# TensorE multiplies the unit matrix by itself in its short waits at three stage edges

### Which function is being tuned?

```python
x = x + tanh(g_xattn[0]) * L0_xattn(layernorm(x), ctx, ctx, ...)   # 16 heads over 77 context rows
x = x + tanh(g_ffn[0])   * L0_ffn(layernorm(x), ...)               # soft mixture: 256 slots, 16 experts
x = x + tanh(g_xattn[1]) * L1_xattn(layernorm(x), ctx, ...)        # causal self, cross attention, MLP
x = x + tanh(g_ffn[1])   * L1_ffn(layernorm(x), ...)               # top-2 of 8 experts, and a shared MLP
```

### What does the change do?

A helper issues products of the 128x128 unit matrix with itself (f32) into a PSUM bank that no step uses at that time. They are put behind steps of TensorE in the unrolled turns alone: 14 in the first stage's fill, 23 in its drain (blocks 14 and 15), 42 in the third stage's fill (blocks 0 and 1). Three waits of TensorE on semaphores are added with them.

```diff
+def busy(pe, bank, unit, n):
+
+    for _ in range(n):
+        pe.matmul(bank, unit, unit, start=True, stop=True)
...
@@ first stage: queries, scores
                 last.then_inc(q_mm.sem, 1)
+                if isinstance(b, int) and b == 0:
+                    busy(pe, psL[:, 0, 0:P], ident[:], 2)
...
                 last.then_inc(sc_mm.sem, 1)
+                if isinstance(b, int) and b == 0 and u < 2:
+                    busy(pe, psL[:, 0, 0:P], ident[:], 6)
...
+            def busy_late(b, previous, last):
+                if isinstance(b, int) and b >= NB - 2:
+                    busy(pe, psS[:, 0, 0:P], ident[:], last if b == NB - 1 else previous)
...
@@ first stage: turn_xu, logits, turn_logits, turn_comb, turn_disp, slot_inputs
                 turn4(psR, xn).then_inc(xut_mm.sem, 1)
+                busy_late(b, 0, 2)
...
                 last.then_inc(lg_mm.sem, 1)
+                busy_late(b, 0, 3)
...
+                busy_late(b, 0, 2)
...
                 need(pe, ce_done, b)
+                if isinstance(b, int) and b == NB - 2:
+                    need(pe, sub_done, NB - 1)
                 turn4(psR, comb).then_inc(ct_mm.sem, 1)
+                busy_late(b, 5, 5)
...
                 turn4(psR, dispT).then_inc(dt_mm.sem, 1)
+                busy_late(b, 1, 2)
...
                 last.then_inc(sl_mm.sem, 1)
+                busy_late(b, 3, 0)
...
@@ third stage
+            def busy_early(b, *number):
+                if isinstance(b, int) and b < len(number):
+                    busy(pe, psH[:, 0, 0, 0:P], ident[:], number[b])
...
                 turn4(psT, SL[:, :, b, :] if isinstance(b, int) else slT).then_inc(so_mm.sem, 1)
+                busy_early(b, 1, 1)
...
                 last.then_inc(mix_mm.sem, 1)
+                if isinstance(b, int) and b == 0:
+                    busy_early(b, 8)
+                    need(pe, lns["l3"]["mvd"], b)
+                    busy_early(b, 6)
+                    need(pe, lns["l3"]["rss"], b)
+                    busy_early(b, 3)
...
                 turn4(psT, y).then_inc(yt_mm.sem, 1)
+                busy_early(b, 1, 1)
...
                 last.then_inc(sa_mm.sem, 1)
+                busy_early(b, 3)
...
                 mm(psT[:, 0:YW], E[:, 2, :], y[:, 1, :], False, True).then_inc(sao_mm.sem, 1)
+                busy_early(b, 3, 4)
...
                 turn4(psT2, y1).then_inc(y1t_mm.sem, 1)
+                busy_early(b, 1)
...
                 last.then_inc(ca_mm.sem, 1)
+                busy_early(b, 4)
...
                 last.then_inc(pct_mm.sem, 1)
+                busy_early(b, 1)
...
                 last.then_inc(cao_mm.sem, 1)
+                busy_early(b, 5)
```

### Where does the old version spend its time?

The page is one execution under the profiler, slowest core; times in us unless marked ns, Lnnn a source line. Parts: engine busy times, 40 slices in busy tenths (PEclk is TensorE's granted clock), DMA queues, the critical chain, the costliest instruction groups (busy, mean ns, idle before and its releaser), DMA issues.

```text
span 1031.3 us, 22818 instructions
## 1 busy us (share of the span) xinstructions
PE 940.7 (91%) x6365; PEld 798.2 (77%) x6365; DVE 769.5 (75%) x2336; ACT 575.9 (56%) x1344; POOL 398.8 (39%) x571
## 2 busy tenths in 40 slices
PE   4999999999998756999999999997999995999995
PEld 3666666666665434999999999987888884999995
DVE  3677777777775325788888888889878878888884
ACT  1688888888886632344344344443555632666663
POOL 1011111111111001354445345445577651777775
PEclk9999999999999767999999999999999997999998
DMA  7664754755730250001001001100124445777775
GB/s 216 165 156 119 173 134 122 167 136 126 165 100 1 62 174 27 27 28 53 26 26 53 26 26 41 39 7 2 33 77 134 140 138 191 126 125 129 129 128 68
DMA packets 91811, 98.41 MB, mean 95 GB/s; under 512 B 14992, under 2 KB 85472, under 8 KB 91744
## 3 DMA queue, kind: packets, MB, share of 16 engines
q1 hardware_dynamic: 77504, 79.11, 29.4%
q0 software_dynamic: 13680, 17.84, 10.1%
q10 hardware_dynamic: 560, 0.66, 0.2%
HBM read 30.18 MB, written 59.01 MB: 86 GB/s over the span
## 4 chain that ended last, share of the span: by engine, by line
PE 55%; DVE 5%; issue 1%; ACT 1%; POOL 1%; DMA 1%; POOLq 0%; DVEq 0%; ACTq 0%
PE c_out L1351 3%; PE c_turned L1362 3%; PE c_cross L1351 3%; PE c_mlp L1355 3%; PE c_hidden L1355 3%; PE c_hidden L1357 3%; PE c_hidden L1356 3%; PE c_mlp L1356 3%; PE c_mlp L1357 3%; PE m_gate L2175 2%; PE m_gate L2176 2%; PE m_gate L2177 2%; PE c_scores L1351 2%; PE c_turned L1351 1%; PE m_router L2097 1%; PE m_gate L2120 1%
## 5 line engine op out<-in xcount | busy, mean ns | idle before, releaser
L1680 POOL DMA_INDIRECT out<-early_weights,aim x71 | 110.5, 1556 | 57.9 <-DMA out<-early_weights,aim 29.0
L1167 ACT ACTIVATE f_hidden<-c_hidden,f_b 128x256 f32<-128x256 f32 x128 | 53.6, 470 | 66.4 <-PE c_hidden L1357 66.4
L1355 PE MATMUL c_mlp<-f_w_hi,f_hidden_hi 128*128 128x256 f32 x256 | 80.7, 315 | 7.5 <-DVE f_hidden_lo L1285 7.5
L1655 POOL DMA_INDIRECT sorted_rows<-m_z,slot_i x64 | 70.2, 1097 | 36.7 <-DVE slot_i L1882 19.0
L1355 PE MATMUL c_hidden<-y2T_hi,f_w_hi 128*128 128x256 f32 x256 | 77.5, 303 | 0.0
L1357 PE MATMUL c_hidden<-y2T_hi,f_w_lo 128*128 128x256 f32 x256 | 72.6, 284 | 0.0
L1356 PE MATMUL c_hidden<-y2T_lo,f_w_hi 128*128 128x256 f32 x256 | 72.6, 284 | 0.0
L1357 PE MATMUL c_mlp<-f_w_hi,f_hidden_lo 128*128 128x256 f32 x256 | 72.4, 283 | 0.0
L1356 PE MATMUL c_mlp<-f_w_lo,f_hidden_hi 128*128 128x256 f32 x256 | 72.4, 283 | 0.0
L774 PE MATMUL ps_probT<-ident,prob 128*77 128x128 f32 x512 | 68.0, 276 | 3.7 <-ACT prob L505 3.2
L622 DVE TENSOR_REDUCE mx<-ps_scores 128x8 f32<-128x616 f32 x64 | 50.9, 796 | 26.4 <-PE ps_scores L708 26.3
(11 more groups left out here) (349 smaller groups left out, 3094.4 us busy)
## 6 DMA issues: line engine op xcount, KB each, us to landing
sorted_rows<-no_row SPq DMA_DIRECT2D x15, 2340.0 KB, 12.1
m_z<-sorted_rows SPq DMA_DIRECT2D x71, 130.0 KB
early_weights<-expert_chunks SPq DMA_DIRECT2D x8, 640.0 KB, 6.2
combT<-combineT_all SPq DMA_DIRECT2D x16, 256.0 KB, 2.3
slT<-slots_all SPq DMA_DIRECT2D x16, 256.0 KB, 2.5
out<-x_all SPq DMA_DIRECT2D x8, 512.0 KB
x_all<-x SPq DMA_DIRECT2D x15, 256.0 KB, 11.3
f_w_stage<-L_xattn_w SPq DMA_DIRECT2D x4, 512.0 KB, 3.6
```

The lines of the kernel that those rows point to most:

```text
L1167: last = act.activation(hf[:, q % 2, j, :], psH[:, q % 2, j, :], ACT.Relu, bias=fb1[:, c_:c_ + 1])
L1355: pe.matmul(out, lh, rh, start=start, stop=False, skip_group_check=shared)
L1655: pool.indirect_dma_start(out=sorted_rows[:, :], in_=zn[:, b % 3, t, :], in_offset=None, out_offset=bass.IndirectOffsetOnAxis(ap=slot_i[:, ...
L1680: pool.indirect_dma_start(out=self.out[:, :], in_=xo[:, i % XO, :], in_offset=None, compute_op=ALU.add, out_offset=bass.IndirectOffsetOnAx ...
```

### How long did it take before?

| what | value |
|---|---|
| median of three runs | 1037.29 us (1036.86 to 1037.44) |
| profiled execution | 1033.01 us, span 1031.3 us |
| PE busy | 940.7 us, 91% of the span |
| DVE, ACT, POOL busy | 769.5, 575.9, 398.8 us |
| mean granted TensorE clock | 0.963 |
| granted clock in 22 to 24, 24 to 28, 30 to 32 us | 0.66, 0.50, 1.00 |
| granted clock in 330 to 332, 332 to 334, 334 to 346 us | 1.00, 0.81, 0.50 |
| granted clock in 368 to 374, 374 to 376, 376 to 378, 378 to 394 us | 0.50, 0.95, 0.90, 0.50 |
| granted clock in 396 to 400, 402 to 408, 410 to 412 us | 1.00, 0.50, 1.00 |

### What happened to the run time?

The kernel now needs 1.4% less time.

The changed kernel takes 1020.11 us (median of four runs, 1018.67 to 1020.59), the kernel before 1037.07 us beside it (1033.32 to 1037.44): a ratio of 0.9862, with an interval from 0.9827 to 0.9898. The two medians differ by 17.0 us, where 11.4 were forecast; the ratio, taken of 1037.07 us, comes to 14.3 us (10.6 to 17.9). The profiled execution took 1018.67 us, with a span of 1016.9 us.

A forecast was written before the change was run, and what follows sets the result against it. Bound by a chain of dependent steps alternating TensorE with VectorE, ScalarE and GpSimd, at half clock; excess won 2 + 4.4 + 5 = 11.4 us, from 1037.29 us to 1026 us, 8 times in 10 between 1022 and 1031.5.

The forecast's parts named there:

- The cause: Three touched stretches: pieces between short waits run at granted clock 0.50, nearly twice as long; added products hold the clock up.
- way to the other side: All touched stretches: clock falls all the same, every product slow and late by some tenths, 1040 us; chance of slower 0.03.
- The delays: Waits holding added products: products must end before the awaited operand comes; delays should stay under 1 us.
- price of a product: Added products at half clock: about 0.28 us each, a quarter of a turn; five take 1.4 us, just inside their waits.
- The drain: First stage's drain: logits, slot products and three turns return to full rate, 1.2 + 1.8 + 1.4 = 4.4 us.
- The first fill: First stage's fill: two pairs of scores products (1.40 to 0.79 us) and the turn of probabilities give about 2 us.
- The third fill: Third stage's fill: turns, scores and mix groups hold up to 7 us of excess; 5 us counted.
- The premise: Third stage's fill, first wait of 5.32 us: the added products fill less than half of it.
- The caution: Third stage's fill, first wait: the clock may still fall there once, so 5 us counted of up to 7.

### Why was the prediction right, and where its sum fell short?

**The cause.** The gain is TensorE's granted clock. The forecast read the pieces between short waits as running at half clock (1.2 GHz, a granted clock of 0.50), and took added products to keep it at full. They do: the piece lengths fall to their full-rate values (3.78 to 1.99, 2.92 to 1.57, 1.40 to 0.79 us) and the granted clock in the first stage's drain reads 1.00 instead of 0.50. With the same 79 instructions in the same places, but one column computed in each, the clock fell as before, the pieces were slow again (3.78, 2.92 and 1.40 us) and the kernel took 1035.83 us, 0.9996 of the time before. With the added waits alone it took 1036.83 us, a ratio of 1.0022. So the time comes from the clock, and neither from instructions being there nor from waits. The forecast's way to the other side, that the clock falls all the same and the time is 1040 us, did not come about. The Trainium skill, on the page "TensorE: Matmul & The Clock Gate", section "What's actually happening", calls the throttled clock the default, which activity releases; the trace agrees, with the drain's 0.50 against 1.00.

**The delays.** The forecast held that products end before the awaited operand comes, with delays under 1 us. Right: in the changed kernel TensorE still waits 0.2 to 0.8 us ahead of each real step behind them. Its price of a product was too low, though: 0.28 us at half clock, a quarter of a turn (four transposes). A product leaves two records where one transpose of a turn leaves one; six took 1.60 us at full clock (0.27 us each), a single one took 0.64 us at half clock, and even those of one column took 0.43 us each there. So the margin that the forecast claimed, five within a wait of 1.48 us at half clock, was not there; it was not needed, since the clock stayed up. With the one-column products, where it fell, the turn behind the long wait started 6.9 us after the mix instead of 5.3 (mix from 374.22 for 3.78 us, turn at 384.91), and no idle time was left ahead of it.

**The drain.** Forecast 4.4 us, 3.87 between the two traces. All five pieces became as short as forecast, but the turn of the logits was not on the chain, where the forecast had put all of them: the step behind it waits for ScalarE's combine weights and not for this turn. Whether the turn takes 1.12 us or 0.66, that step starts 1.84 us after it does, so the 0.46 us won there gave nothing. Before the change, then after it:

```profile
336.77 1.12 PE L728 MATMUL ps_logitsT<-ident,logits_scaled 128*128 128x128 f32 x4 [0.93 <-ACT logits_scaled L493]
338.61 1.11 PE L728 MATMUL ps_turned<-ident,comb 128*128 128x128 f32 x4 [0.73 <-ACT comb L526]
```

```profile
333.67 0.66 PE L734 MATMUL ps_logitsT<-ident,logits_scaled 128*128 128x128 f32 x4 [0.26 <-ACT logits_scaled L499]
...
335.51 0.66 PE L734 MATMUL ps_turned<-ident,comb 128*128 128x128 f32 x4 [0.74 <-ACT comb L532]
```

**The first fill.** Forecast 2 us, 2.03 in the pair of traces, and it is carried through the 280 us of the loop behind it. That the number came out so closely is in part luck of the execution: in other executions without the products the same stretch was up to 4.5 us longer than in the changed kernel.

**The third fill: the step that failed.** The forecast took 5 of 7 us, since products would cover less than half of a 5.3 us wait and the clock "may still fall there once". It did not fall: the turn behind the wait took 0.66 us and the stretch gave 6.43 us between the two traces. The premise was wrong by the forecast's own price (17 products at 0.28 us are 4.8 us), and in the trace the 17 products left 1.3 us of the 5.3 us behind the mix idle (0.47 and 0.79). The caution named the right place, and its 2 us were the right price of a fall: with the 17 products of that wait taken out, the clock did fall there, the turn took 1.12 us, and the third fill was 2.2 us longer (37.65 against 35.43).

**The size, and why one execution is not the kernel.** The forecast counted 11.4 us; the two traces differ by 14.4. Of the 3.0 us between, 1.4 lie in the third fill, 0.3 in the second stage and 1.9 in the rest of the program, which the change does not touch and which differs by as much between executions; the drain gave 0.5 less, and the first scores started 0.15 later. The medians differ by 17.0 us, and the 2.6 us on top come with the four runs of the kernel before that stand beside the result (1033.32 to 1037.44). In 41 other runs, taken beside the experiments, the kernel before took 1028.43 to 1040.64 us, 1034.5 on average, which is 14.4 us above the changed kernel's 1020.11. The profile that the forecast was read from (1033.01 us) lies near the middle of these 41: 16 of them took no longer.

Where the clock falls and rises differs from execution to execution of the same program. The mean granted clock of the 41 runs goes from 0.971 to 0.949; the 16 at 0.960 or lower took 1037.4 us on average, the 16 above 0.9645 took 1031.3. A second trace without the products, of an execution of 1036.87 us, shows where: against the changed kernel its fill is 4.5 us longer, its drain 2.3, its second stage 1.6 and its third fill 8.9, where the profile of the forecast had 2.0, 3.9, 0.3 and 6.4. These four differences add up to 17.3 us by the one trace and to 12.6 by the other. With products these stretches have nearly one length (26.58 us for the drain in all three traces that have its products), and the four runs of the changed kernel lie within 1.9 us. So the change removes a spread as well as a mean. The Trainium skill, on the page "TensorE: Matmul & The Clock Gate", section "What's actually happening", calls the number of slow matmuls at a kernel's start "run-variable"; the trace agrees, with slow scores of block 0 in two of four pairs in one execution (22.84 and 25.98 us) and in four of four in another.

**What stays open.** With the products of the first stage's fill alone the kernel took 1028.49 us, with those of the drain alone 1032.81 and with those of the third stage's fill alone 1025.75, where the kernel before took 1036.36 beside them. The fill's products so gave 6.9 us by their ratio (4.1 to 9.8), where the traces seen account for 2.0 to 4.5 in their own stretch. In the one trace with these products alone the later stretches are as long as in the profile before (30.42, 20.92 and 41.91 us against 30.45, 20.92 and 41.86), so nothing there shows that the fill moves them; the difference stays unexplained. The slowest runs of the kernel before, at a clock of 0.949 to 0.954 and 1039 to 1041 us, have no trace.

### What carries over to other kernels?

Where a chain of engines makes TensorE wait a microsecond or two at a time, compare the same step's length inside the steady loop and at the stage's edge. If it nearly doubles, unit products into a bank that no step uses can win that excess back. Here they ended within the waits at full clock (six took 1.60 us in a wait of 1.74); at half clock they would not have, since even six of one column took 2.72 us there. Whether fewer products would hold the clock was not run. Price the change from several executions, and time the kernel before in many runs: two traces of it put the excess at 12.6 and 17.3 us, and four runs and 41 put its time at 1037.07 and 1034.5 us. Look for what is left: the first turn and mix of the third stage still run at half clock (1.08 and 3.37 us) behind a stage border with no products, and so does the start of the fourth stage, where TensorE idles for 8.07 us up to 851.50 us and the granted clock is 0.50 from 846 to 858 us.

### What did the runs show of the hardware?

In the executions traced here the column of the granted clock reads 1.00 until the first change that it records, also where the work is slow: in 20 to 32 us of one execution it said 1.00 while four pairs of scores took 1.40 us each against 0.79 at full rate. The mean clock of a run therefore misses slow time at the start. The Trainium skill, on the page "TensorE: Matmul & The Clock Gate", section "Seeing it yourself", warns that trace events of the clock have been "observed to be unreliable"; this trace agrees for its first 340 us, in which the column shows no change.

A product of one column was not much cheaper than a full one. At full clock, five of one column took 1.17 us and five of 128 columns 1.28, in the same place of the drain:

```profile
327.41 1.17 PE L141 MATMUL ps_scores<-ident 128*128 128x1 f32 x10
```

```profile
323.18 1.28 PE L141 MATMUL ps_scores<-ident 128*128 128x128 f32 x10
```

At half clock 17 of one column took 7.25 us, 0.43 us each. The weight loads beside them, two to a product, have a median of 0.33 us.
